# An experts' stage worked in pairs of blocks instead of one by one

**Trace summary.** How to read it: one execution, slowest core, us unless ns; L and a number is a source line. 1 busy time by engine, 2 the same in 40 slices (tenths; PEclk the granted TensorE clock), 3 DMA queues, 4 the chain that set the end, 5 groups by cost and what they waited for, 6 DMA issues and landing times. The chain is left out here.

```text
span 809.8 us, 19063 instructions
## 1 busy us (share of the span) xinstructions
PE 691.9 (85%) x4834; PEld 585.6 (72%) x4834; DVE 622.1 (77%) x2175; ACT 564.3 (70%) x1349; POOL 522.5 (65%) x549
## 2 busy tenths in 40 slices
PE   7899999999989999999999998713999999999200
PEld 3677788788868778778778776512999999999200
DVE  2337898889878878878888786642998898988197
ACT  3587887887777877877887786222888888888100
POOL 2233457887667767767787676562677777767573
PEclk9699999999999999999999997555999999999655
DMA  5312222232222232132131223014777777766298
GB/s 184 99 43 82 68 95 67 78 109 65 85 91 68 74 102 66 72 106 66 69 112 54 83 93 83 28 57 134 194 203 199 198 204 200 205 188 183 89 326 241
DMA packets 94510, 96.38 MB, mean 119 GB/s; under 512 B 10305, under 2 KB 77250, under 8 KB 92402
## 3 DMA queue, kind: packets, MB, share of 16 engines
q1 hardware_dynamic: 75570, 70.00, 31.3%
q0 software_dynamic: 8768, 18.24, 6.4%
q10 hardware_dynamic: 10112, 7.49, 2.9%
HBM read 69.93 MB, written 23.66 MB: 116 GB/s over the span
## 5 line engine op out<-in xcount | busy, mean ns | idle before, releaser
L1587 POOL DMA_INDIRECT pair_out<-yb,target x144 | 145.0, 1007 | 59.8 <-issue 44.6
L677 POOL DMA_INDIRECT lists<-ext,pos x128 | 136.0, 1063 | 35.1 <-issue 34.8
L619 POOL TENSOR_TENSOR rstd<-var,neg_half 128x4 f32<-128x4 f32 x47 | 54.9, 1168 | 83.1 <-DVE var L1247 30.9
L88 PE MATMUL bank<-hs_hi,w_up_hi 128*128 128x256 f32 x288 | 88.2, 306 | 0.3
L992 PEld LDWEIGHTS bank<-xc,wts 128*128 128x128 f32 x512 | 65.2, 200 | 26.1 <-issue 23.5
L772 ACT ACTIVATE seg<-csb,cs 128x128 f32<-128x128 f32 x256 | 81.2, 392 | 1.4 <-DMA csb<-cs_rows 1.4
L90 PE MATMUL bank<-hs_hi,w_up_lo 128*128 128x256 f32 x288 | 81.7, 284 | 0.0
L89 PE MATMUL bank<-hs_lo,w_up_hi 128*128 128x256 f32 x288 | 81.6, 283 | 0.0
L992 PE MATMUL bank<-xc,wts 128*128 128x64 f32 x512 | 73.9, 290 | 8.7 <-DVE wts L1214 7.1
L88 PE MATMUL bank<-tap_x_hi,h_hi 128*128 128x256 f32 x256 | 80.0, 312 | 0.0
L1662 PE MATMUL bank<-wo_sb,act_t 128*128 128x128 f32 x576 | 76.7, 276 | 2.8 <-DVE act_t L1706 2.8
(11 more groups left out here) (252 smaller groups left out, 2101.6 us busy)
## 6 DMA issues: line engine op xcount, KB each, us to landing
w1b<-w SPq DMA_DIRECT2D x72, 258.0 KB
csb<-cs_rows SPq DMA_DIRECT2D x16, 1024.0 KB, 4.6
xb<-lists SPq DMA_DIRECT2D x72, 132.0 KB
y<-pair_out SPq DMA_DIRECT2D x32, 256.0 KB, 5.4
xa<-u SPq DMA_DIRECT2D x16, 256.0 KB, 3.5
xr<-u SPq DMA_DIRECT2D x16, 256.0 KB, 3.0
out<-res ACTq DMA_DIRECT2D x16, 256.0 KB, 5.3
mb<-mod_rows SPq DMA_DIRECT2D x16, 192.0 KB, 3.6
```

The lines of the kernel that those rows point to most:

```text
L88: pe.matmul(out, left_hi, right_hi, start=start, stop=False)
L619: pool.tensor_tensor(dst[:, :], src[:, :], g.neg_half[:, :], ALU.pow).then_inc(done, 1)
L677: pool.indirect_dma_start(out=g.lists, out_offset=bass.IndirectOffsetOnAxis(ap=pos[q][:, k, c:c + 1], axis=0), in_=ext[:, c, :], in_offset ...
L1587: pool.indirect_dma_start(out=g.pair_out, out_offset=bass.IndirectOffsetOnAxis(ap=target[q][:, s:s + 1], axis=0), in_=yb[q][:, s, :], in_o ...
```

**Old kernel.**

| what | before |
|---|---|
| median of 3 runs | 812.62 us (809.16 to 813.34) |
| span of the profiled execution | 809.8 us |
| TensorE matmuls busy over the span | 691.9 us, 85% |
| VectorE busy | 622.1 us, 77% |
| ScalarE busy | 564.3 us, 70% |
| GpSimd busy | 522.5 us, 65% |

**Computes.**

```python
for e in range(E):                                   # E = 8, T x 128 tokens
    h = jnp.einsum('btd,hd->bth', x, W1[e]) + b1[e]  # up: 128 -> 512
    a, b = jnp.split(h, 2, axis=-1)
    g = a * jax.nn.sigmoid(b)
    eo = jnp.einsum('bth,dh->btd', g, Wo) + bo       # down: 256 -> 128
    out = out + eo * comb[..., e:e + 1]              # top-2 weights
```

**Patch.** The step of every engine now covers two blocks. TensorE's step is: two transposes, two down projections, two up projections. ScalarE's and VectorE's steps follow that order; the copy of the rows and the copy of the weights become functions of their own, and so do the two subtractions. The order of the loads, and of the scatters, is not changed.

```diff
+        def pairs(eng, step):
+
+            last = NBLK // DEEP - 1
+            for q in range(0, DEEP, 2):
+                step(q, 0, q)
+            with eng.Fori(1, last) as r:
+                for q in range(0, DEEP, 2):
+                    step(DEEP * r + q, r, q)
+            for q in range(0, DEEP, 2):
+                step(DEEP * last + q, last, q)
...
@@ -1592,12 +1603,15 @@
 
         @block.scalar
         def _(act):
-            def high_parts(i, r, q):
+            def hs_high(i, r, q):
 
                 act.wait_ge(t_done, i + 1)
                 wait(act, lin_up, i - 1)
                 act.activation(hs[q % 2][0][:, :], ps_t[q % 2][:, 0:BLK], ACT.Copy).then_inc(hs_hi, 1)
+
+            def w_high(i, r, q):
                 act.wait_ge(w1_loaded[q], 16 * r + 16)
+                wait(act, lin_up, i - 1)
                 act.activation(w_up[q % 2][0][:, :], w1b[q][:, 0:2 * H], ACT.Copy).then_inc(w_hi, 1)
 
             def gates(i, r, q):
@@ -1618,18 +1632,21 @@
                                    scale=weight[q][:, s:s + 1]).then_inc(yb_ready, 1)
 
             def step(i, r, q):
+                gates(i, r, q)
                 if more(i, 2):
-                    high_parts(*at(i, r, q, 2))
-                if more(i, 1):
-                    gates(*at(i, r, q, 1))
-                if not isinstance(i, int) or i:
-                    weigh(*at(i, r, q, -1))
-
-            high_parts(0, 0, 0)
-            high_parts(1, 0, 1)
-            gates(0, 0, 0)
-            rounds(act, step)
-            weigh(NBLK - 1, NBLK // DEEP - 1, DEEP - 1)
+                    w_high(*at(i, r, q, 2))
+                gates(*at(i, r, q, 1))
+                if more(i, 2):
+                    hs_high(*at(i, r, q, 2))
+                    w_high(*at(i, r, q, 3))
+                    hs_high(*at(i, r, q, 3))
+                weigh(i, r, q)
+                weigh(*at(i, r, q, 1))
+
+            for i in range(2):
+                hs_high(i, 0, i)
+                w_high(i, 0, i)
+            pairs(act, step)
 
         @block.tensor
         def _(pe):
@@ -1666,14 +1683,18 @@
             def step(i, r, q):
                 if more(i, 2):
                     turn(*at(i, r, q, 2))
-                if more(i, 1):
-                    up(*at(i, r, q, 1))
+                    turn(*at(i, r, q, 3))
                 down(i, r, q)
-
-            turn(0, 0, 0)
-            turn(1, 0, 1)
-            up(0, 0, 0)
-            rounds(pe, step)
+                down(*at(i, r, q, 1))
+                if more(i, 2):
+                    up(*at(i, r, q, 2))
+                    up(*at(i, r, q, 3))
+
+            for i in range(2):
+                turn(i, 0, i)
+            for i in range(2):
+                up(i, 0, i)
+            pairs(pe, step)
 
         @block.vector
         def _(dve):
@@ -1688,11 +1709,13 @@
                                          ALU.mult, ALU.add).then_inc(target_ready, 1)
                 dve.tensor_scalar(block_base[:, :], block_base[:, :], float(BLK), None, ALU.add).then_inc(base_ready, 1)
 
-            def low_parts(i, r, q):
+            def hs_low(i, r, q):
 
                 dve.wait_ge(hs_hi, i + 1)
                 dve.tensor_tensor(hs[q % 2][1][:, :], ps_t[q % 2][:, 0:BLK], as_f32(hs[q % 2][0][:, :]), ALU.subtract)\
                     .then_inc(hs_ready, 1)
+
+            def w_low(i, r, q):
                 dve.wait_ge(w_hi, i + 1)
                 dve.tensor_tensor(w_up[q % 2][1][:, :], w1b[q][:, 0:2 * H], as_f32(w_up[q % 2][0][:, :]), ALU.subtract)\
                     .then_inc(w_ready, 1)
@@ -1715,18 +1738,23 @@
                                   bc(g.bo_bc[:, :], 1, NS), ALU.add).then_inc(sum_ready, 1)
 
             def step(i, r, q):
+                glu(i, r, q)
                 if more(i, 2):
-                    low_parts(*at(i, r, q, 2))
-                if more(i, 1):
-                    targets(*at(i, r, q, 1))
-                    glu(*at(i, r, q, 1))
+                    w_low(*at(i, r, q, 2))
+                glu(*at(i, r, q, 1))
+                if more(i, 2):
+                    hs_low(*at(i, r, q, 2))
+                    w_low(*at(i, r, q, 3))
+                    hs_low(*at(i, r, q, 3))
+                targets(i, r, q)
+                targets(*at(i, r, q, 1))
                 add_bias(i, r, q)
-
-            low_parts(0, 0, 0)
-            low_parts(1, 0, 1)
-            targets(0, 0, 0)
-            glu(0, 0, 0)
-            rounds(dve, step)
+                add_bias(*at(i, r, q, 1))
+
+            for i in range(2):
+                hs_low(i, 0, i)
+                w_low(i, 0, i)
+            pairs(dve, step)
```

**Outcome.** Slower: a run takes 10.5% more time than it did.

The changed kernel took 895.07 us (median of 4, 893.28 to 898.87) against 812.98 us for the kernel before in the same comparison. The ratio is 1.1052, with a 95% interval of 1.1001 to 1.1104: slower, by 82 us.

What follows compares the result with a forecast made beforehand. It took TensorE as the limit before and a target-to-load loop as the limit after: 0.85 + 2.5 + 3.85 = 7.2 us a pair against 5.27. Over some 34 pairs 66 us, plus drain 2 and fill 1: 812.6 + 69 makes 882 us (853 to 908).

Steps and rivals of the forecast that it cites:

- TensorE as the limit before: Experts' stage of the kernel before: TensorE busy 99.84 of 100 us, a pair every 5.27, little to win.
- the targets' place as the harm: VectorE's target rows come behind both blocks' subtractions; before, they released a load buffer 6.6 us before the transpose needing it.
- four buffers as too few: Load buffers: the next pair of steps already needs the load, so four-deep buffers give no depth.
- a loop from target to target: Experts' stage: target, loads, ScalarE's and VectorE's work, next target close a loop of 7.2 us a pair against 5.27.
- the landing of the weights: Weights' load in the loop: there by 2.68 us, taken as 2.5.
- 7.2 us a pair: Length of the loop across a pair: 0.85 + 2.5 + 3.85, against 5.27 before.
- the loop over the first block's weights: From target's end 0.25 us to x load, 0.6 more to the weights' issue, then 2.5 for landing.
- 3.85 of work: ScalarE's copies 0.63, 0.35 and 0.63, two sigmoids 0.84; VectorE's two subtractions and next target an estimated 1.4.
- the 66 forecast for 34 pairs: Experts' stage: 66 us lost to the loop over some 34 pairs, 7.2 us each against 5.27.
- the forecast 3 us for the fill and drain: Ends of the stage: drain with two blocks' scatters adds perhaps 2 us, the fill 1.
- The counter-case: Experts' stage: loads land early enough, TensorE keeps full rate, its gaps close, end at 808 us; chance of faster 0.04.
- about 0.14 us a pair: TensorE in the experts' stage: closing its small gaps could bring some 0.14 us a pair.

**Why the prediction was right, and where it was off.**

The forecast was 882 us (853 to 908), slower with a chance of 0.92; measured were 895.07 us.

**The main cause.** The change put the target rows of a block at the end of VectorE's step. A load buffer may be filled again only when its target rows are computed, and with four buffers and steps of two blocks the next step already needs that load. So the loads' issue and landing, hidden before, became part of a loop of 7.84 us a pair, where TensorE's work takes 5.3. With eight buffers instead of four and every engine's order left as the change made it, the experts' stage (from the first to the last copy of transposed rows) fell from 272.9 to 227.4 us, so 45.5 us of its 84.9 us of growth went; with four buffers but a pair's two weights' loads issued ahead of its row loads, it fell to 228.8 us. Late target rows alone, put into the kernel before without pairs, made it 4.7% slower (854.92 us). TensorE's lower clock in some stretches is not the cause: pairs at either level took the same on average (7.79 and 7.78 us, in the last section).

**What the prediction named, and the runs bear out.** It named TensorE as the limit before (99.84 us of 100 busy), the targets' place as the harm, four buffers as too few, and a loop from target to target. It sized the landing of the weights at 2.5 us; the profile of the changed kernel has 2.7, and 2.2 for the rows. The Trainium skill, page "DMA: Bandwidth & Descriptors", section "Anatomy of one DMA — SWDGE (gpsimd) path", gives a transfer issued by GpSimd some 2.0 us fixed plus its bytes at 436 GB/s; an estimate by it is 2.6 us for 258 KB and 2.3 for 132 KB. The trace agrees, though these loads are issued by SyncE.

**The term that was mis-sized: 7.2 us a pair.** The prediction led the loop over the first block's weights, 0.85 us behind the target, took 2.5 for their landing, and added 3.85 of work. The trace leads it over the second block's weights: the queue issues four loads in a row, and the last goes out 3.14 us behind the target's start (0.43 to the first, then 0.64, 1.45 and 0.62) and is copied 3.08 later. VectorE stands idle 0.68 us for that copy; 7.89 less 0.68 is 7.2, the forecast. The step that failed is the load that closes the loop: the prediction did not count the queue's own pace. That the rest meets the forecast so closely is in part luck. From the target's end the trace has 0.86 us to the issue of the first weights, 2.66 to their copy (forecast: 2.5) and, without the 0.68, 3.69 from there to the end of the next target (forecast: 3.85). The 3.85 was made up of ScalarE's copies and sigmoids with 1.4 for VectorE; in the trace VectorE alone fills that time behind the first copy, with a gated product (0.87 us) that the sum did not have, while the second sigmoids run beside it. Over the stage a pair took 7.69, and the loop held for nearly all of 35.5 pairs: 84.9 us instead of the 66 forecast for 34 pairs. Against that, the forecast 3 us for the fill and drain did not come: the stretch before the first copy of rows was 3.5 us shorter, and the one from the last copy to the end 0.3 us longer.

**What it did not see: a second loop behind the first.** Only the loop over the loads was weighed against TensorE. With the loads out of the way a pair still took 6.4 to 6.5 us, in two different ways of removing them (eight buffers; weights' loads first): bias, weighting, sigmoid, product, and the rest of VectorE's step stood in one ring. Beside the longer loop it showed no cost, so the forecast was not harmed by it: VectorE waited 1.42 us for the first sigmoids of a pair, but ScalarE still stood idle 0.55 us behind them, until the first weights had landed. But undoing the load wait gives back only about half. On top of eight buffers, moving the targets to the head of the step took the stage from 227.4 to 203.3 us, and moving the weighting behind the next sigmoids from 203.3 to 183.0, with the whole kernel at 815.91 us, a ratio of 0.9986 to before. This split holds in this order of steps only: with four buffers the targets' move alone reached 862.44 us, as VectorE then waited for the scatters of an earlier pair (28.1 us in 100).

**The counter-case.** The prediction said that, were the loads early enough, TensorE's gaps would close at about 0.14 us a pair. With eight buffers and both moves a pair took 5.15 us against 5.30, a gain of 0.15, or 5.0 us over the stage, and the longer drain took 5.0 us back. That the size fits is luck: the prediction gave no working for 0.14, TensorE's idle time in the kernel before was only 0.16 us in 100, and it did not shrink (99.84 us busy before, 99.57 in that run). What rose is the matmuls recorded in these 100 us, from 835 to 850; why they stand closer was not tried.

**What to carry to other kernels.**

When work is regrouped into larger steps, count for each ring of buffers the time from the instruction that frees a slot to the one that needs it filled again, in the new order, and set it against issue, queue and landing: a ring of four blocks is only two steps of two. Then walk every other ring of waits around the step in the same way, since removing the longest shows the next (7.69, then 6.41, then 5.73, then 5.15 us a pair here). What frees a buffer belongs early in a step, and what nobody waits for soon (here the weighting) belongs behind what the next engine waits for; an early place can meet another wait on the same ring, as the scatter did.

**What the runs showed of the hardware.**

The load queue has a pace of its own. With row and weights' loads alternating, the next block's row load never followed a weights' load by less than 1.31 us in the traces of the stage, whether or not it had anything to wait for, while a weights' load could follow its row load after 0.55 us. Where two row loads came one behind the other (a pair's two weights' loads issued ahead of its two row loads), both took 1.00 us together. In the alternating order the next block's number is read between the two loads. Where the weights went first, both numbers were read ahead of all four loads, and at the start of that run's stage, with the buffers still free, a row load followed a weights' load by 0.52 us (560.39 to 560.91 us). So the rest of the 1.31 us is probably that read; no run changed it alone.

TensorE's granted clock fell in stretches of the changed kernel without an effect on the mean time of a pair: it was 0.57 from 780 to 788 us and 1.00 from 788 to 796, a mixture of 1.2 and 2.4 GHz in the first and 2.4 GHz in the second. At about 683 us, where matmuls of 256 columns started every 0.21 us instead of 0.12, TensorE had stood idle for 1.81 us shortly before, until 679.92, waiting for rows. Of the 31 pairs between 582 and 823 us, counted from first row load to first row load, 13 had a mean granted clock of 0.98 or more and took 7.79 us on average (7.62 to 7.96), and 12 had 0.87 or less and took 7.78 (7.43 to 8.27). In single pairs the slower matmuls do show: in the one from 784.13 to 791.91 us VectorE's gated product waited 1.99 us for TensorE, but its later waits for the weights were 0.20 us instead of 1.34 in the pair from 683.19 us, and the pair took 7.78. The page "TensorE: Matmul & The Clock Gate" of the Trainium skill, Part 1, says that the default state is throttled and that activity releases the throttle; the trace agrees, in that both levels appear in the changed kernel's stage, where TensorE waits for rows 22.7 us in 100, and 1.00 alone in the same 100 us of the kernel with eight buffers and both moves, which has no such wait.
